# Placing the transposes of x behind the selector sums, at every second unit

## The edit

`TWO_AT` gets new units. A two is now handled at the odd unit that is the last one at most 4 units (before: exactly 3 units) ahead of its first use, rounded up to odd, and four twos in place of three are handled at the end of the chunk before. Written out, seven of the sixteen entries change: two 0 from unit 58 to 57, two 1 from 60 to 59, and two 2 from 62 to 61, all in the chunk before; two 3 from unit 0 of its own chunk to unit 63 of the chunk before; two 6 from 6 to 5; two 10 from 22 to 21; two 14 from 46 to 45. All seven were even and are now odd; the other nine (1, 3, 9, 13, 17, 27, 33, 39, 53) were odd before and keep their units. `FIRST_TWO_AT`, for the first chunk, stays. The program does each move on TensorE, ScalarE and VectorE alike, once for each of three chunks.

```diff
@@ -74,9 +74,10 @@
 X_SLOTS = 4
 
 
+
 TWO_AT = {}
 for m in range(M):
-    TWO_AT[m] = (0, max(first_step(m) // 2 - 3, 0)) if m > 2 else (-1, 58 + 2 * m)
+    TWO_AT[m] = (0, (first_step(m) // 2 - 4) | 1) if m > 3 else (-1, 57 + 2 * m)
 FIRST_TWO_AT = {m: (0, max(first_step(m) // 2 - (1 if m < 9 else 3), 0)) for m in range(M)}
```

## The program it belongs to

```python
e = jnp.stack([tbl_0[ids[:, 0]], tbl_1[ids[:, 1]],
...
    row, col = np.triu_indices(num_fields, k=1)
    p = x[:, row]
    q = x[:, col]
    out = jnp.einsum('bni,oni,bno->bn', p, kernel, q)
...
    h = jnp.concatenate([z, dense_ctx], axis=1)
    h = jnp.maximum(h @ W_top1 + b_top1, 0.0)
    h = jnp.maximum(h @ W_top2 + b_top2, 0.0)
    y = h @ W_top3
```

## Where the time went without the edit

| | |
|---|---|
| median of three runs | 853.68 us (852.64 to 854.83) |
| profiled execution, its own time | 852.04 us |
| its span, first to last instruction | 850.2 us, mean granted TensorE clock 0.989 |
| TensorE matmul busy | 761.5 us (90% of the span) |
| VectorE busy | 677.7 us (80%) |
| GpSimd busy | 496.8 us (58%) |
| ScalarE busy | 131.6 us (15%) |
| TensorE idle before `t_ps` matmuls (L291), ended by VectorE's products | 25.7 us |
| TensorE idle before transposes (L274), ended by a gather | 54.6 us, 9 times; 0 after 190 us of the span |
| pair stage of the later three chunks | from about 240 us to about 760 us |

### One profiled run, no edit

One profiled execution on the slowest core, in us unless ns is written; L12 is line 12 of the kernel. 1 busy time (PEld: TensorE's weight loads), 2 busy tenths in 40 slices (PEclk: granted clock), 3 DMA queues, 4 the chain that ended last, 5 costly groups with the idle time before them and its releaser, 6 DMA issues.

```text
span 850.2 us, 13581 instructions
## 1 busy us (share of the span) xinstructions
PE 761.5 (90%) x5680; PEld 410.3 (48%) x5680; DVE 677.7 (80%) x623; ACT 131.6 (15%) x209; POOL 496.8 (58%) x518
## 2 busy tenths in 40 slices
PE   0257999999999999999999999999999999989997
PEld 0134444454545454454554444545444444445885
DVE  3556878888988888899988888989888888996321
ACT  3511110010121110001210101001210000112542
POOL 6777777774677777744777777546777760000000
PEclk9979999999999999999999999999999999999999
DMA  7611111111111111110111111111111134001000
GB/s 244 199 25 27 28 40 27 38 28 27 25 40 27 40 30 40 28 30 16 40 27 27 43 28 41 21 29 24 40 27 40 28 87 175 14 1 58 5 0 1
DMA packets 28821, 36.44 MB, mean 43 GB/s; under 512 B 13396, under 2 KB 13908, under 8 KB 28760
## 3 DMA queue, kind: packets, MB, share of 16 engines
q0 software_dynamic: 16384, 16.81, 9.3%
q1 hardware_dynamic: 12376, 18.76, 6.5%
HBM read 31.33 MB, written 4.33 MB: 42 GB/s over the span
## 4 chain that ended last, share of the span: by engine, by line
PE 71%; POOL 10%; issue 8%; DVE 8%; ACT 3%; DMA 1%; DVEq 0%; ACTq 0%
PE t_ps L291 34%; PE z_ps L302 25%; POOL landing L258 10%; DVE product L469 7%; PE x_ps L274 4%; ACT x_hi L384 2%; PE t_ps L331 2%; PE t_ps L333 2%; PE t_ps L332 2%; PE t_ps L347 1%; PE t_ps L346 1%; PE t_ps L345 1%; ACT xt L379 0%; DVE w_lo L475 0%; DMA landing<-tbl,ids_sb 0%
## 5 line engine op out<-in xcount | busy, mean ns | idle before, releaser
L469 DVE TENSOR_TENSOR product<-t_ps,xt 128x1024 f32<-128x1024 f32 x512 | 593.5, 1217 | 33.8 <-PE t_ps L291 30.1
L258 POOL DMA_INDIRECT landing<-tbl,ids_sb x512 | 496.1, 969 | 201.8 <-issue 152.8
L291 PE MATMUL t_ps<-x_hi,k_split 64*128 64x512 f32 x2048 | 351.8, 421 | 27.0 <-DVE product L469 25.7
L291 PEld LDWEIGHTS t_ps<-x_hi,k_split 64*128 64x128 f32 x2048 | 176.0, 188 | 177.5 <-DVE product L469 142.5
L302 PE MATMUL z_ps<-product,selector 128*32 128x512 f32 x2048 | 246.5, 598 | 1.3 <-DVE product L469 1.2
L291 PE MATMUL t_ps<-x_lo,k_split 64*128 64x512 f32 x1024 | 204.3, 394 | 0.0
L379 ACT ACTIVATE xt<-x_ps 128x512 f32<-128x512 f32 x64 | 38.3, 598 | 613.1 <-PE x_ps L274 613.1
L302 PEld LDWEIGHTS z_ps<-product,selector 128*32 128x32 f32 x2048 | 53.4, 109 | 125.1 <-issue 83.7
L291 PEld LDWEIGHTS t_ps<-x_lo,k_split 64*128 64x128 f32 x1024 | 98.2, 187 | 22.2
L460 DVE TENSOR_TENSOR x_lo<-xt,x_hi 128x512 fp32r<-128x512 f32 x64 | 44.4, 694 | 77.2 <-ACT x_hi L384 76.4
L274 PE MATMUL x_ps<-identity,landing 128*128 128x128 f32 x256 | 44.5, 300 | 54.6 <-DMA landing<-tbl,ids_sb 54.6
(11 more groups left out here) (27 smaller groups left out, 128.9 us busy)
## 6 DMA issues: line engine op xcount, KB each, us to landing
xt<-kern SPq DMA_DIRECT2D x16, 512.0 KB, 4.8
landing<-tbl,ids_sb POOLq DMA_INDIRECT x512, 2.4
z_scratch<-z_stage SPq DMA_DIRECT2D x16, 256.0 KB, 2.0
z_raw<-z_scratch SPq DMA_DIRECT2D x4, 1024.0 KB, 10.3
z_scratch<-dense_t SPq DMA_DIRECT2D x64, 2.0 KB
w_raw<-w SPq DMA_DIRECT2D x1, 1024.0 KB, 5.7
w_raw<-w SPq DMA_DIRECT2D x1, 512.0 KB, 6.9
ids_sb<-ids SPq DMA_DIRECT2D x4, 64.0 KB, 2.2
```

Source lines behind the costliest of these rows:

```text
L258: pool.indirect_dma_start(out=landing[:, n % LANDING, t, a, :], out_offset=None, in_=tables[2 * m + a][:, :], in_offset=bass.IndirectOffse ...
L291: last = pe.matmul(t_ps[:, g % T_SLOTS, half, :], k_split[rows, s, part, :], x[rows, slots[half], :], start=first, stop=final)
L469: dve.tensor_tensor(product[:, g % PRODUCT_SLOTS], t_ps[:, g % T_SLOTS], factor, op=ALU.mult)\
```

## A guess before measuring

The prediction took TensorE as the bound in the pair stage (90% busy, VectorE 80%) and summed 853.7 + 17.4 for 21 moves + 3 for two 3 = 874 us, between 870 and 877 us.

## On the chip

Change in run time: +2.4%.

| | before | after |
|---|---|---|
| median | 853.93 us (852.64 to 854.83, 4 runs) | 874.15 us (873.69 to 875.20, 4 runs) |
| ratio | | 1.024, 95% interval 1.0222 to 1.0257 |
| span of the profiled execution | 850.2 us | 871.9 us |
| TensorE matmul busy | 761.5 us | 763.4 us |
| TensorE idle before `t_ps` matmuls, ended by VectorE's products | 25.7 us, 34 times | 45.9 us, 56 times |

What follows compares the result with a forecast made beforehand.

Steps and rivals of the forecast that it cites:

- The price of a move: Pair stage: each two moved from an even to an odd unit costs 0.83 us; 21 moves cost 17.4 us.
- the sums cover that delay: Pair stage, even units: selector sums hide VectorE's wait for ScalarE's copy and its x_lo, so transposes cost only 0.57 us.
- The strongest case against the forecast: Pair stage: wait comes from VectorE's lag, not odd units; moved twos still cost 0.57 us, 852 us; within 0.3%: chance 0.03.
- Two 3 pays 1.0 us more: Unit 63: x_hi waits for two 15's slot, so VectorE then TensorE wait about 1.0 us longer; three chunks make 3 us.
- Gathers have room: Gathers feeding the transposes would add no wait, since none held TensorE after 190 us.

## Looking back

### Why the prediction was right, and what it left out

The kernel went from 853.93 to 874.15 us; the forecast was 874 us. The mechanism and its prices held, but that the two agree to 0.2 us is partly chance. The forecast's growth is 20.4 us, while the two profiled executions differ by 21.7 us: in the stage of the moves by 22.3 us, with a slow stretch of 1.6 us in it that the forecast did not have, and ahead of that stage by 0.6 us the other way.

**Main cause.** The moved twos (a two is a pair of fields that `TWO_AT` places) make VectorE late, and TensorE waits for it: its wait for products grew from 25.7 to 45.9 us. In the pair stage VectorE's program has `x_lo` of a two ahead of the products of the same unit. At an odd unit, just behind the selector sums, VectorE has run dry, stands about 1.22 us for ScalarE's `x_hi` and takes 0.69 us for `x_lo`. Four contractions follow on TensorE with only three slots of `t_ps`, and the fourth waits 0.77 us for the odd unit's first product. At an even unit VectorE is still busy with products when `x_hi` is done, so it loses only the 0.69 us, and the 1.9 us of sums, two contractions later, cover that. With the transposes and copies left at the odd units and `x_lo` alone made one unit later, in place under the sums, the kernel took 832.4 us, 42 us less than the changed kernel, and TensorE's waits for products over 500 us of the pair stage fell to 0.3 us. (All 48 twos of the later three chunks stood at odd units there and gained, not only the 21 moved ones.) That shows the cause. The place of the transposes on TensorE is not part of it: with them at odd units a stretch from sums to sums then took 5.62 us, as at an even unit before (5.61 us).

**The price of a move, 0.83 us, 21 times.** The size was right. It was the difference between a period (from one start of the selector sums to the next) with transposes at an odd unit (6.44 us) and one at an even unit (5.61 us), both read from the kernel before. In the changed kernel the moved twos have periods of 6.44 us too. The reason given for the even unit, that the sums cover that delay, was only in part right: the longer part of it, the 1.22 us that VectorE stands for `x_hi`, does not arise there, and the sums have only `x_lo` to cover. That the price does not hang on the stage of the chunk or on the distance between twos was shown with all twos at even units: in the later three chunks all the waits of 0.77 us vanished, and the kernel took 844.6 us. The strongest case against the forecast, that the wait belonged to a lag of VectorE that even spacing would ease (852 us), fell with it.

**Two 3 pays 1.0 us more.** Right, at 1.10 us, three times. At unit 63, to which the diff moves it, its `x_hi` reuses the slot of two 15, which the last contraction of that unit still reads. The copy began 0.04 us after that contraction ended, and TensorE's wait was 1.87 us instead of 0.77 us. With two 3 alone moved, the wait was again 1.87 us.

**What the forecast left out.** The longer wait can be followed by a stretch at a lower TensorE clock, which costs a second time. In the profiled run of the changed kernel, the period behind one of the three waits for two 3 took 8.08 us instead of 6.44 us, with a granted clock of 0.58 over 4.1 us and 1.00 again over the next 3.9 us. That came once, for 1.6 us. With two 3 alone moved it came behind all three, and that kernel took 862.3 us (864.0 us in the profiled run) where the two prices alone give 859. With all twos at even units the clock was 0.50, the lower of its two levels, over 5.9 us behind a wait of 2.84 us. The Trainium skill, "TensorE: Matmul & The Clock Gate", section "Part 1: The HAM clock gate", has TensorE's clock fall from 2.4 to 1.2 GHz after idleness and come back with activity. In these two levels and in that order the trace agrees. What decides that one wait of 1.87 us is followed by it and the next is not stayed open.

**Gathers have room.** Right for the changed kernel: no transposes waited for a gather in the pair stage after the first chunk. The room is small: with all twos at even units, eight in a row at 5.62 us against 10.0 us of gathers for each, transposes waited 2.84 to 2.91 us once for each of the later three chunks, and with what followed it took 13 of the expected 22 us.

### What to carry to other kernels

When two placements of the same work stand in one trace, measure from one mark of the steady rhythm to the next for each, and multiply the difference by the number of moves; here this forecast 20.4 us for the stage of the moves where the two traces differ by 22.3 us, and 1.6 us of the rest was a stretch at a lower clock, which no such difference holds. Before moving a producer "behind" some other work, ask which instruction of an in-order queue now stands ahead of the critical ones, and how much work lies between it and the next stretch that can hide it; a consumer's queue can often be reordered alone. And when a wait is removed, look at the next supplier: here four landing places and 10 us for each gathered two were the next bound.

### What the runs showed of the hardware that I had not expected

Waits of TensorE as short as 1.87 us were followed, some of them, by a granted clock of half, and others as long were not. Of the waits of 1.87 to 1.91 us, none of one in the kernel before, one of four in the changed kernel and four of four with two 3 alone moved were followed by it; of the three waits for gathers of 2.84 to 2.91 us with all twos at even units, two were. After the first chunk, no wait of 0.77 us in any profiled run was followed by a longer period. Behind a wait of 1.87 us the slow stretch took 1.5 to 1.6 us more than the same work at 2.4 GHz: the sums took 3.00 to 3.41 us instead of 1.92 us, and the transposes, in one of these stretches, 1.12 us instead of 0.66 us. In the first of the waits with two 3 alone moved, the clock did not fall while TensorE stood: it was still 1.00 over those 1.87 us and the 0.89 us of contractions behind it, and 0.59 over the 3.98 us of sums and transposes that followed.
